# An attention and feed-forward layer: scores from two-part float32r splits in place of three-part bf16 splits

**Profiler page.** How to read it: one execution, slowest core, us unless ns; L and a number is a source line. 1 busy time by engine, 2 the same in 40 slices (tenths; PEclk the granted TensorE clock), 3 DMA queues, 4 the chain that set the end, 5 groups by cost and what they waited for, 6 DMA issues and landing times. The chain is left out here.

```text
span 3075.3 us, 67855 instructions
## 1 busy us (share of the span) xinstructions
PE 2915.2 (95%) x26944; PEld 1024.0 (33%) x26944; DVE 2759.7 (90%) x2836; ACT 2471.7 (80%) x4552; POOL 221.8 (7%) x392
## 2 busy tenths in 40 slices
PE   9937999999999999999999999999999999998897
PEld 5622222222222222222222222222222222224665
DVE  7839999999999999999999999999999999983776
ACT  4423889998988898999889999889889988996443
POOL 3000000000000000000000000000000000002453
PEclk9977999999999999999999999999999999999999
DMA  7644222222222222222222222222222222224442
GB/s 245 247 168 141 68 76 77 78 76 77 78 78 75 76 75 80 79 80 79 79 79 77 78 77 75 77 77 78 76 78 78 77 77 76 76 74 142 126 124 62
DMA packets 144181, 285.69 MB, mean 93 GB/s; under 512 B 26096, under 2 KB 65904, under 8 KB 143760
## 3 DMA queue, kind: packets, MB, share of 16 engines
q1 hardware_dynamic: 143888, 281.60, 29.6%
HBM read 213.10 MB, written 69.21 MB: 92 GB/s over the span
## 5 line engine op out<-in xcount | busy, mean ns | idle before, releaser
L674 DVE TENSOR_REDUCE b_chunk_max<-pair 128x1 f32<-128x1024 f32 x2048 | 2412.9, 1220 | 163.2 <-PE pair L511 140.9
L639 ACT ACTIVATE b_probs<-pair 128x512 f32<-128x512 f32 x4096 | 2230.9, 598 | 262.5 <-PE pair L541 55.6
L564 PE MATMUL pair<-b_probs,b_v 128*32 128x512 f32 x8192 | 1060.7, 593 | 44.9 <-ACT b_out L622 44.7
L511 PE MATMUL pair<-b_k,b_q 54*128 54x512 bf16 x4096 | 791.8, 383 | 62.7 <-DVEq L678 44.5
L541 PE MATMUL pair<-b_q,b_k 105*32 105x512 bf16 x8192 | 811.7, 385 | 2.9 <-ACT b_probs L639 1.1
L511 PEld LDWEIGHTS pair<-b_k,b_q 54*128 54x128 bf16 x4096 | 197.0, 93 | 820.6 <-issue 593.5
L541 PEld LDWEIGHTS pair<-b_q,b_k 105*32 105x32 bf16 x8192 | 215.8, 93 | 744.3 <-ACT b_probs L639 699.8
L551 PE MATMUL pair<-b_qa,b_ka 51*128 51x512 bf16 x2048 | 390.5, 378 | 3.8 <-ACT b_probs L639 3.5
L554 PE MATMUL pair<-b_qb,b_kb 54*128 54x512 bf16 x2048 | 389.4, 377 | 0.0
L564 PEld LDWEIGHTS pair<-b_probs,b_v 128*32 128x32 f32 x8192 | 248.5, 109 | 149.5 <-ACT b_probs L639 62.9
L695 POOL TENSOR_TENSOR b_neg_parts<-b_neg_max,b_zeros 128x16 bf16<-128x16 f32 x64 | 14.1, 220 | 2439.6 <-DVE b_neg_max L666 2439.6
(11 more groups left out here) (70 smaller groups left out, 1062.8 us busy)
## 6 DMA issues: line engine op xcount, KB each, us to landing
b_ka<-k_parts SPq DMA_DIRECT2D x128, 204.0 KB
b_k<-k_parts SPq DMA_DIRECT2D x192, 128.0 KB
v_rows<-a_v SPq DMA_DIRECT2D x4, 4096.0 KB, 18.8
b_q<-q_parts SPq DMA_DIRECT2D x128, 128.0 KB
b_kb<-k_parts SPq DMA_DIRECT2D x128, 128.0 KB
b_v<-v_rows SPq DMA_DIRECT2D x64, 256.0 KB
out_raw<-b_out SPq DMA_DIRECT2D x64, 256.0 KB, 2.0
b_k<-k_parts SPq DMA_DIRECT2D x64, 204.0 KB
```

Source lines behind the costliest of these rows:

```text
L511: last = nc.tensor.matmul(scores1[c % 2][:, i * N:(i + 1) * N], q1[par][a:a + R1, t * P:(t + 1) * P], k1[par][a:a + R1, keys + i * N:keys ...
L564: last = nc.tensor.matmul(out_ps[32 * j:32 * j + VW, :], v2[par][:, t, :], probs[:, t % PR, j * N:(j + 1) * N], start=(t == 0), stop=(t == ...
L639: nc.scalar.activation(probs[:, t % PR, j * N:(j + 1) * N], scores2[(b + par) % XB][:, :], ACT.Exp).then_inc(exp_done, 1)
L674: nc.vector.tensor_reduce(chunk_max[par][:, c:c + 1], scores1[c % 2][:, :], AX.X, ALU.max).then_inc(chunk_read, 1)
```

**Old kernel.**

| | before |
|---|---|
| median time | 3079.74 us |
| profiled execution: its time, its span | 3077.08 us, 3075.3 us |
| TensorE matmul busy | 2915.2 us, 95% |
| VectorE busy | 2759.7 us, 90% |
| ScalarE busy | 2471.7 us, 80% |
| granted TensorE clock, mean | 0.985 |
| DMA share from 60 to 90 us (projections) | 0.80, 295 GB/s |
| TensorE busy from 60 to 90 us | 30.00 of 30.00 us |
| VectorE busy from 180 to 210 us (between the phases) | 0.00 of 30.00 us |

**Computes.**

```python
Q = (x @ Wq + bq).reshape(B, S, H, Hd)        # K, V alike
scores = einsum('bqhd,bkhd->bhqk', Q, K) * Hd ** -0.5
scores = scores + slopes[:, None, None] * (arange(S)[None, :] - arange(S)[:, None])
out = einsum('bhqk,bkhd->bqhd', softmax(scores), V).reshape(B, S, D) @ Wo + bo
x = layernorm(x + out)
x = layernorm(x + (gelu((x @ U1) @ V1 + b1) @ U2) @ V2 + b2)
```

**Modification.** q and k are split into two float32 parts, the first rounded by an activation that writes float32r; the scores are sums of three products of parts. Both passes read the same operands: up to 54 rows, the constant ones and (for pass two) the maxima among them, at partition 0 and again at partition 64, in three generations instead of two. Each score block is one float32r matmul of 128 by 512 in a 64-row half of the array; blocks and pass-one products alternate between the halves. The value product stays float32 and is issued in two halves of 256 queries, one before each pair of blocks. The maxima are turned by a matmul into a slot of the ring of pass two. The core of the diff:

```diff
-PARTS = 3
+PARTS = 2
-R2 = 6 * HD + 3 * PARTS
+R2 = R1 + PARTS
+VH = N // 2
+GEN = 3
+TURN_BLOCK = 13 * NB + 2
+def exact(ap):
+    return ap.bitcast(F32R)
...
-                    nc.scalar.activation(parts[names[n]][:, c, 0, j * N:(j + 1) * N], banks[i % 8][:, :], ACT.Identity,
+                    nc.scalar.activation(exact(parts[i // NB][:, 0, j * N:(j + 1) * N]), banks[i % 8][:, :], ACT.Identity,
                                          bias=bias[:, c:c + 1], scale=scale).then_inc(part1_out, 1)
...
-                    nc.vector.tensor_tensor(rest[:, i % 2, :], full[:, i % 2, :], dst[:, c, 0, cols],
-                                            ALU.subtract).then_inc(rest_ready, 1)
-                    dve.wait_ge(rest_ready, b * QK + (i + 1))
-                    nc.vector.tensor_copy(dst[:, c, 1, cols], rest[:, i % 2, :]).then_inc(part2_out, 1)
-                    dve.wait_ge(part2_out, b * QK + (i + 1))
-                    nc.vector.tensor_tensor(dst[:, c, 2, cols], rest[:, i % 2, :], dst[:, c, 1, cols],
+                    nc.vector.tensor_tensor(exact(parts[i // NB][:, 1, cols]), full[:, i % 2, :], parts[i // NB][:, 0, cols],
                                             ALU.subtract).then_inc(split_done, 1)
...
+    def load_scores(sp, head):
+        q, k, done, s = q_parts[head], k_parts[head], scores_in[head % GEN], head % GEN
         for a in (0, 64):
+            sp.dma_start(q_sb[s][a:a + 2 * HD, :], q[0:HD, :].partition_broadcast(2)).then_inc(done, 16)
+            sp.dma_start(q_sb[s][a + 2 * HD:a + 3 * HD + PARTS, :], q[HD:SPLIT_ROWS, :]).then_inc(done, 16)
+            sp.dma_start(k_sb[s][a:a + 2 * HD, :], k[0:2 * HD, :]).then_inc(done, 16)
+            sp.dma_start(k_sb[s][a + 2 * HD:a + 3 * HD, :], k[HD:2 * HD, :]).then_inc(done, 16)
+            sp.dma_start(k_sb[s][a + 3 * HD + PARTS:a + R1, :], k[2 * HD:SPLIT_ROWS, :]).then_inc(done, 16)
...
+                def pass1_half(head, c, half):
+                    t, keys, a, s = c // 2, c % 2 * CHUNK + half * N, (1 - half) * 64, head % GEN
...
+                    made = nc.tensor.matmul(scores1[c % 2][:, half * N:(half + 1) * N],
+                                            exact(q_sb[s][a:a + R1, t * P:(t + 1) * P]),
+                                            exact(k_sb[s][a:a + R1, keys:keys + N]), start=True, stop=True)
+                    made.then_inc(chunk_made, 1)
...
+                def turn_max(head):
+                    slot = turn_slot(head)
+                    pe.wait_ge(max_split, head + 1)
+                    wait_slot(slot)
+                    nc.tensor.matmul(scores2[slot % XB][0:PARTS * NT, 0:P], neg_parts[head % 2][:, :], ident[:, :],
+                                     start=True, stop=True).then_inc(max_turned, 1)
+                def block_of(head, t, j):
+                    b, a, s = t * NB + j, j % 2 * 64, head % GEN
...
+                    nc.tensor.matmul(scores2[slot % XB][:, :], exact(k_sb[s][a:a + R2, t * P:(t + 1) * P]),
+                                     exact(q_sb[s][a:a + R2, j * N:(j + 1) * N]), start=True, stop=True).then_inc(block_made, 1)
...
                     for j in range(NB):
+                        last = nc.tensor.matmul(out_ps[32 * j:32 * j + VW, half * VH:(half + 1) * VH], v2[head % 2][:, t, :],
+                                                probs[:, t % PR, j * N + half * VH:j * N + (half + 1) * VH],
+                                                start=(t == half == 0), stop=(t == NT - 1 and half == 1))
+                    last.then_inc(half_added, 1)
+                def step(head, t):
+                    for half in range(2):
+                        if t >= LAG:
+                            values(head, t - LAG, half)
+                        elif head > 0 and t < LAG - 1:
+                            values(head - 1, NT + t - LAG, half)
+                        elif head > 0 and half == 0:
+                            values(head - 1, NT - 1, 0)
+                            values(head - 1, NT - 1, 1)
+                        if t * NB + 2 * half == TURN_BLOCK and head < BH - 1:
+                            turn_max(head + 1)
+                        beyond, c = divmod(2 * (t + SKEW) + half, CH)
+                        ahead = head + 1 + beyond
+                        block_of(head, t, 2 * half)
+                        if ahead < BH:
+                            pass1_half(ahead, c, 0)
+                            pass1_half(ahead, c, 1)
+                        block_of(head, t, 2 * half + 1)
```

More of the change, by code:

```diff
@@ L8 @@
 F32 = mybir.dt.float32
-BF16 = mybir.dt.bfloat16
+F32R = mybir.dt.float32r
 ALU = mybir.AluOpType
@@ L27 @@
 SCALE = float(HD) ** -0.5
-PARTS = 3
+PARTS = 2
 SPLIT_ROWS = PARTS * HD + PARTS
 VW = 2 * HD
+def exact(ap):
+    return ap.bitcast(F32R)
 def split_constant(x):
[L35 to L40, removed]
+    x = x.astype(np.float32)
+    bits = x.view(np.uint32)
+    kept = (bits + np.uint32(0x7FF) + ((bits >> np.uint32(12)) & np.uint32(1))) & np.uint32(0xFFFFF000)
+    high = kept.view(np.float32)
+    return np.stack([high, x - high], axis=-2)
 def alibi_rows():
@@ L83, in project_and_split @@
         full = sb("full", [P, 2, N])
-        rest = sb("rest", [P, 2, N])
-        parts = {n: sb("parts_" + n, [P, KC, PARTS, S], BF16) for n in names}
+        parts = [sb(f"parts{i}", [P, PARTS, S]) for i in range(len(HALVES) - 1)] + [x_room[:, 2:4, :]]
         v_sb = sb("v", [P, H, NT, VW])
@@ L189, in store @@
                     for j in range(PARTS):
-                        sp.dma_start((q_parts, k_parts)[n][bass.ds(b * H + c * HH, HH), j * HD:(j + 1) * HD, :],
-                                     parts[names[n]][:, c, j, :]).then_inc(parts_stored[i], 16)
+                        row = (j if n == 0 else 1 - j) * HD
+                        sp.dma_start((q_parts, k_parts)[n][bass.ds(b * H + c * HH, HH), row:row + HD, :],
+                                     parts[i][:, j, :]).then_inc(parts_stored[i], 16)
                 if more:
@@ L347, in sem, with several @@
         return ctx.enter_context(nc.semaphore("b_" + name))
[L349 to L356, removed]
+    def several(make, count, name, *args):
+        return [make(f"{name}{i}", *args) for i in range(count)]
+    q_sb, k_sb = several(sb, GEN, "q_", [P, S]), several(sb, GEN, "k_", [P, S])
+    v2 = several(sb, 2, "v_", [P, NT, VW])
     probs = sb("probs", [P, PR, S])
-    chunk_max = two(sb, "chunk_max", [P, CH])
-    neg_max = two(sb, "neg_max", [P, NT])
-    neg_rest = two(sb, "neg_rest", [P, NT])
+    chunk_max = several(sb, 2, "chunk_max", [P, CH])
+    neg_max = several(sb, 2, "neg_max", [P, NT])
     zeros = sb("zeros", [P, NT])
[L362 to L365, removed]
+    neg_parts = several(sb, 2, "neg_parts", [P, PARTS * NT])
+    neg_rows = several(sb, 2, "neg_rows", [PARTS * NT, P])
+    ident = sb("ident", [P, P])
+    out_sb = several(sb, 2, "out_", [P, N])
     scores1 = pairs[0:2]
@@ L371, in attention @@
     pool_cleared = sem("pool_cleared")
-    pass1_in = two(sem, "pass1_in")
-    pass2_in = two(sem, "pass2_in")
-    max_in = two(sem, "max_in")
+    scores_in = several(sem, GEN, "scores_in")
+    v_in = several(sem, 2, "v_in")
+    max_in = several(sem, 2, "max_in")
     chunk_made = sem("chunk_made")
@@ L394, in landed @@
[L394 to L406, removed]
-        for a in (0, 64):
[L408 to L434, removed]
@@ new lines, in landed, with slot_of, turn_slot, read @@
+    def landed(head, gens, loads):
+        return (head // gens + 1) * 16 * loads
+    def slot_of(head, b):
+        return 1 + head * (BLOCKS + 1) + b + (1 if b >= TURN_BLOCK and head < BH - 1 else 0)
+    def turn_slot(head):
+        return 0 if head == 0 else 1 + (head - 1) * (BLOCKS + 1) + TURN_BLOCK
+    def read(slot):
+        return XB + slot + 1
+    def halves_added(head, t, half):
+        return 2 * PR + (head * NT + t) * 2 + half + 1
+    def load_scores(sp, head):
+        q, k, done, s = q_parts[head], k_parts[head], scores_in[head % GEN], head % GEN
+        for a in (0, 64):
+            sp.dma_start(q_sb[s][a:a + 2 * HD, :], q[0:HD, :].partition_broadcast(2)).then_inc(done, 16)
[3 more added lines that the diff above has]
+            sp.dma_start(k_sb[s][a + 3 * HD + PARTS:a + R1, :], k[2 * HD:SPLIT_ROWS, :]).then_inc(done, 16)
@@ L436, in set_ones, with load_values @@
+    def load_values(sp, head):
+        sp.dma_start(v2[head % 2][:, :, :].rearrange("p t w -> p (t w)"), v_rows[head]).then_inc(v_in[head % 2], 16)
     def set_ones(pool):
-        for operand in (*q1, *k1, *q2, *k2, *qa, *ka, *qb, *kb):
+        for operand in (*q_sb, *k_sb):
             nc.gpsimd.memset(operand[:, :], 1.0).then_inc(ones_set, 1)
     def load_first_heads(sp):
[L443 to L446, removed]
+        sp.wait_ge(ones_set, 2 * GEN)
+        load_scores(sp, 0)
+        load_scores(sp, 1)
+        load_values(sp, 0)
@@ L453, in _ @@
             def _(sp):
[L454 to L473, removed]
```

(148 more changed lines are left out.)

144 lines of the change are left out of this document (38 added, 106 removed).

**Predicted.** The prediction took VectorE to bound the kernel where the change acts: 3079.7 us, less 75 us of VectorE idle time taken back, plus 8 us for more stored bytes and first-head loads, gives 3012 us, range 2960 to 3130 us.

**After the run.** Change in run time: +2.9%.

The kernel became slower: 3170.42 us (median of four runs, 3163.78 to 3174.24) against 3078.96 us, a ratio of 1.0292 with a 95% interval of 1.0271 to 1.0313.

The account below looks back on a forecast made before the run.

Parts of the forecast that it names:

- float32r score products: TensorE, per step: eight products as four paired slots at the bf16 rate, 0.88 + 0.86 = 1.74 us, perhaps 2.1 us.
- the 2.2 us that it worked out for the kernel before: TensorE, per step before the change: six slots of 0.22 us (1.32 us) and the value product of 0.86 us.
- The first phase: Projection stores a third more bytes of q and k, first head loads more before starting: 8 us added.
- The waits for the maxima: Steady stretch: VectorE's waits for first-pass scores, 80.1 us, should mostly go; 75 us of about 110 us idle taken back.
- the forecast of slower: Whole kernel: slower by over 0.2%, chance 0.24.
- The strongest rival: Float32r takes twice the bf16 time or halves don't overlap: TensorE 2.62 us a step, about 3240 us; no own chance.
- VectorE's floor: Steady stretch: two row maxima of 1.179 us a step, 2.357 us, against 2.465 us a step run.

**Why the prediction was wrong.**

Forecast was 3012 us, faster; measured was 3170 us, slower.

**The main cause: float32r score products.** The prediction held that eight float32r products, in pairs, need about what bf16 products need, so that TensorE would take 1.74 us a step, perhaps 2.1 us with dearer weight loads, and VectorE would go on setting the pace. This is the term that failed, by size, and with it the claim on who sets the pace. TensorE took 2.48 us a step and set the pace itself: with half of the work of each of VectorE's reductions taken away the kernel took 3168.7 us. With the same small tile of constants read by all score products, the kernel took 3163.5 us as float32r and 2929.6 us as bf16, and all else was equal. The type alone costs 234 us, more than the whole 91 us loss; the rest of the rearrangement is a gain that it hides. Against the 1.74 us of the sum, about 0.48 us a step are changes of tiling (below) and about 0.25 us go with the type, 2.47 us together.

Where in the product the type costs was read from the records. The stream is about as fast: float32r products in one half of the array follow each other after 0.23 to 0.24 us, bf16 pairs after 0.22 us. The weight load is twice as long, 185 ns against 93 ns. Between products that start 0.23 to 0.24 us apart there is room for it; here a value product stands between every four score products, the array changes its tiling, and the first load of each group has no product of the group before it to hide behind. With the same constants the group takes 0.66 us against 0.54 us in bf16, and 0.11 us of this lies before the second block starts. Twice a step over 1024 steps, 0.12 us are 246 us, against the 231 us by which the attention stretch shrank (2569.8 to 2338.9 us); in bf16 VectorE, with 3.3 us of idle time, kept it from shrinking further. That the load alone makes up the 0.12 us is argued from the records, not shown by a run that changes only it.

The Trainium skill, "TensorE: Matmul & The Clock Gate", section "Weight-path perf modes — Fast Weight Load (FWL) and DoubleRow", says that the fast load is on when there are 128 weights and their type is not FP32, and that it was measured at about twice the speed on trn2. The page does not say how float32r counts. This trace fits it if float32r counts as FP32: 185 ns against 93 ns for bf16.

**The changes of tiling.** The prediction gave them no term, neither in the 1.74 us after nor in the 2.2 us that it worked out for the kernel before, where the trace has 2.38 us from one value product to the next. There are four a step now (two halves of the value product) where there were two, at 0.10 to 0.14 us each by the bf16 timeline, 0.48 us a step in all; in the kernel before the slots beside the two changes were 0.08 to 0.09 us longer than like ones elsewhere. The Trainium skill, "TensorEngine Tiling (Array Packing)", section "Key Properties", says that changing the tiling mode drains TensorE; these 0.10 to 0.14 us fit that. Yet the halves are needed: with the value product in one piece and everything else as after the change, the kernel took 3374 us, because the ring of three banks holds the fourth block of a step back until the first exponential is done, and the value product then adds its whole 1.0 us to that chain.

**The first phase.** The prediction added 8 us for a third more bytes of q and k and for the larger loads of the first head. The direction was right, the size was not: the first exponential came 38 us later. The DMA share was already 0.80 where the projections run, the stores fell behind, and at their end ScalarE waited 23.5 us for one of them. With the parts cut to 1536 of 2048 columns, so that 24 MB were stored as before and the loads of each head were a quarter shorter too, the kernel after took 3108.5 us, 62 us less; how much of this is the stores and how much the loads was not run apart.

**The waits for the maxima.** The prediction held that turning the maxima in the ring would take back most of VectorE's 80.1 us of waiting for scores, and counted 75 us for it. The mechanism was right: TensorE's wait for their copy is gone. VectorE's wait fell only to 38.2 us in 2300 us, since TensorE was late with the scores; with the score products in bf16 it fell to 0.2 us. What the kernel could gain was bounded by TensorE's step, which had become longer.

**The rival.** The range ended at 3130 us, and the forecast of slower stood at 0.24. The strongest rival had TensorE at 2.62 us a step and 3240 us. Slower, and TensorE as the limit, came true; that its size was near is luck, for its reasons were a stream twice as slow or halves that don't overlap, and neither is so.

**VectorE's floor.** 2.357 us a step was taken as the least it can do. With bf16 constants it did a reduction in 1.137 us on average, 2.27 us a step, so this was no floor; the kernel before, at 2.465 us a step, was not as close to it as its 96% of busy time said. The prediction began from VectorE as the limit of that kernel. The trace speaks for TensorE: its ordinary step took 2.38 us, in which its products follow each other without a wait for VectorE (it waited for VectorE about twice a head, 51.3 us in 2300 us), while VectorE can do the two reductions of a step in 2.27 us. This was not run on the kernel before, so it stays open.

**What to carry to other kernels.**

A busy share and a busy time for each instruction do not say which engine sets the pace: an engine that is fed just in time spends more time on each instruction and shows hardly any idle time (VectorE was 97% busy here, and halving its work changed nothing). Halve its work in an experiment, or lay the issuing engine's timeline out over one period and compare it with the bare streams; where the sum falls short of the period, as 2.2 us did of 2.38 us here, a term is missing. When an element type changes, price its weight load too, and price it where it cannot hide: at the first product behind each change of tiling. Splitting a long instruction to feed a short ring and adding changes of tiling is one and the same step, so both go into the sum. When a phase already runs its DMA at a share of 0.80, as the projections did here, count a third more bytes as time and not as slack: the first exponential came 38 us later.

**What the runs showed of the hardware.**

A row maximum of 128 by 1024 has a record of 1.22 to 1.23 us when it stands alone. In a row without gaps the records overlap and one comes every 1.137 us (with bf16 constants in the score products, 400 to 2700 us, 1940 reductions, idle 3.3 us):

```profile
L640 DVE TENSOR_REDUCE b_chunk_max<-pair 128x1 f32<-128x1024 f32 x1940 | 2205.4, 1215 | 3.3 <-PE pair L494 0.2
```

A float32r product of 54 rows by 512 columns streams about as fast as a bf16 one (0.23 to 0.24 us and 0.22 us apart), and its weight load takes 185 ns against 93 ns, the same for real operands and for constants. A change between 64-row tiles and tiles of 32 columns costs 0.10 to 0.14 us, worked out from the bf16 run against the bare streams.
